# A deep interaction tower: GpSimd's add of 1024 columns as two of 512

**Trace summary.** One profiled execution on the slowest core, in us unless ns is written; L12 is line 12 of the kernel. 1 busy time (PEld: TensorE's weight loads), 2 busy tenths in 40 slices (PEclk: granted clock), 3 DMA queues, 4 the chain that ended last, 5 costly groups with the idle time before them and its releaser, 6 DMA issues.

```text
span 1066.4 us, 18878 instructions
## 1 busy us (share of the span) xinstructions
PE 919.6 (86%) x3692; PEld 688.8 (65%) x3692; DVE 978.1 (92%) x2512; ACT 724.3 (68%) x2349; POOL 788.0 (74%) x421
## 2 busy tenths in 40 slices
PE   0079889998988889888898879899899999999898
PEld 0057667776666667666676657666667778787673
DVE  3069999999999999999999999999999999999990
ACT  2057678886766668665776757777677878888661
POOL 7779867776867778777787777867767777777660
PEclk9999999999999999999999999999999999999998
DMA  4132111111111111011110111101111111111000
GB/s 160 22 96 52 49 48 41 46 46 42 29 36 49 49 39 40 22 49 49 49 41 19 39 49 49 49 24 30 45 47 47 47 47 47 47 47 47 1 1 0
DMA packets 34294, 46.20 MB, mean 43 GB/s; under 512 B 11329, under 2 KB 14145, under 8 KB 34146
## 3 DMA queue, kind: packets, MB, share of 16 engines
q1 hardware_dynamic: 30178, 43.89, 15.0%
q0 software_dynamic: 4096, 2.11, 1.2%
HBM read 6.10 MB, written 0.00 MB: 6 GB/s over the span
## 4 chain that ended last, share of the span: by engine, by line
PE 42%; DVE 35%; issue 17%; POOL 3%; DVEq 1%; SPq 1%; DMA 1%; ACT 0%; POOLq 0%
DVE acc_v L574 17%; PE bank L702 12%; PE bank L703 11%; PE bank L704 11%; DVE z L537 8%; DVE z_hi L260 4%; POOL rows L323 3%; DVE z_lo L260 2%; PE acc L687 2%; PE acc L688 1%; PE acc L689 1%; DVE cur_lo L543 1%; DVE acc_v L569 1%; SPq L301 1%; DVEq L573 1%
## 5 line engine op out<-in xcount | busy, mean ns | idle before, releaser
L351 POOL TENSOR_TENSOR acc_p<-acc_p,terms 128x1024 f32<-128x1024 f32 x223 | 568.6, 2550 | 204.9 <-ACT terms L475 201.6
L574 DVE SCALAR_TENSOR_TENSOR acc_v<-bank,scale,acc_v 128x128 f32<-128x128 f32 x1984 | 533.7, 337 | 7.9 <-PE bank L704 6.2
L475 ACT ACTIVATE terms<-bank,scale 128x128 f32<-128x128 f32 x1792 | 489.8, 396 | 69.9 <-PE bank L704 68.4
L702 PE MATMUL bank<-w_hi,cur_hi 128*128 128x512 f32 x1024 | 427.3, 417 | 82.4 <-DVE acc_v L574 80.8
L703 PE MATMUL bank<-w_lo,cur_hi 128*128 128x512 f32 x1024 | 414.4, 405 | 0.0
L704 PE MATMUL bank<-w_hi,cur_lo 128*128 128x512 f32 x1024 | 413.1, 403 | 0.0
L702 PEld LDWEIGHTS bank<-w_hi,cur_hi 128*128 128x128 f32 x1024 | 197.7, 193 | 164.1 <-DVE acc_v L574 118.4
L704 PEld LDWEIGHTS bank<-w_hi,cur_lo 128*128 128x128 f32 x1024 | 198.2, 194 | 48.5
L703 PEld LDWEIGHTS bank<-w_lo,cur_hi 128*128 128x128 f32 x1024 | 198.7, 194 | 41.7
L449 ACT ACTIVATE z_hi<-z 128x512 fp32r<-128x512 f32 x160 | 100.3, 634 | 168.2 <-DVE z L537 167.9
L537 DVE TENSOR_TENSOR z<-rolled,x_rep 128x512 f32<-128x512 f32 x160 | 176.8, 1120 | 37.3 <-DMA rolled<-x_rep 37.2
(11 more groups left out here) (54 smaller groups left out, 429.3 us busy)
## 6 DMA issues: line engine op xcount, KB each, us to landing
rolled<-x_rep SPq DMA_DIRECT2D x512, 64.0 KB, 2.0
rolled<-x_rep SPq DMA_DIRECT2D x32, 192.0 KB, 2.5
w<-in_w SPq DMA_DIRECT2D x1, 2048.0 KB, 10.4
rows<-in_tbl,ids_sb POOLq DMA_INDIRECT x64
w_top_sb<-in_w_top SPq DMA_DIRECT2D x2, 512.0 KB, 8.1
next_rows<-in_tbl,next_ids POOLq DMA_INDIRECT x64
w<-in_w_forth SPq DMA_DIRECT2D x1, 320.0 KB, 3.2
w_back<-in_w_back SPq DMA_DIRECT2D x1, 320.0 KB, 3.6
```

The costliest lines, as they stand in the source:

```text
L351: nc.gpsimd.tensor_tensor(acc4_p[:, par], acc4_p[:, par], terms[:, place], ALU.add).then_inc(s_added_p, 1)
L475: last = nc.scalar.activation(dest[:, c, hh], bank[:, N2 * hh:N2 * (hh + 1)], ACT.Copy, scale=scale[:, par, h, d:d + 1])
L574: nc.vector.scalar_tensor_tensor(out=total, in0=src, scalar=x_h, in1=total, op0=ALU.mult, op1=ALU.add).then_inc(s_added_v, 1)
L702: nc.tensor.matmul(bank[:], hi, w2_hi[:, g], start=True, stop=False)
```

**Starting point.**

- time, median of 3 runs: 1062.71 us (1061.85 to 1066.62)
- span of the profiled execution, beside its own time: 1066.4 us, 1066.62 us
- VectorE (DVE) busy: 978.1 us, 92%
- TensorE (PE) busy: 919.6 us, 86%
- GpSimd (POOL) busy: 788.0 us, 74%
- ScalarE (ACT) busy: 724.3 us, 68%
- GpSimd, line 351, 223 adds of 1024 columns: 568.6 us, mean 2550 ns; idle before them 204.9 us, 201.6 of it ended by ScalarE's terms
- TensorE idle before line 702: 82.4 us, 80.8 of it ended by VectorE's line 574
- chain that ended last: PE 42%, DVE 35%, issue 17%, POOL 3%

**Computes.**

```python
e = jnp.stack([tbl_f[ids[:, f]] for f in range(32)], axis=1)      # (512, 32, 32)
x0 = prev = e
for W in (filter_0, filter_1):                                    # to 128, to 128
    z = jnp.einsum('bhd,bmd->bhmd', x0, prev)
    z = z.reshape(b, h * m, d)
    cur = relu(jnp.einsum('bpd,pn->bnd', z, W[0]))
    prev = cur
    outs.append(cur)
z = jnp.sum(jnp.concatenate(outs, axis=1), axis=-1)
h = jnp.concatenate([z, dense_ctx], axis=1)
h = jnp.maximum(h @ W_top1 + b_top1, 0.0)
h = jnp.maximum(h @ W_top2 + b_top2, 0.0)
y = h @ W_top3
```

**Change tried.** GpSimd's add of a `terms` buffer is made in two instructions, one for each half of 512 columns. Each waits for ScalarE's signal for its own half, and, after the first add of a tile, for the previous add of the same half. The counts of the waits on `s_added_p` elsewhere are doubled.

```diff
             def add_terms(tile, par, g):
 
-                pool.wait_ge(s_terms, ED * (G * tile + g + 1))
-                if g > 1:
-                    pool.wait_ge(s_added_p, (G - 1) * tile + g - 1)
                 place = TERMS_AT[(G - 1) * par + g - 1]
-                nc.gpsimd.tensor_tensor(acc4_p[:, par], acc4_p[:, par], terms[:, place],
-                                        ALU.add).then_inc(s_added_p, 1)
+                for c in range(ED):
+                    pool.wait_ge(s_terms, ED * (G * tile + g) + c + 1)
+                    if g > 1:
+                        pool.wait_ge(s_added_p, ED * ((G - 1) * tile + g - 2) + c + 1)
+                    nc.gpsimd.tensor_tensor(acc4_p[:, par, c], acc4_p[:, par, c],
+                                            terms[:, place, c], ALU.add).then_inc(s_added_p, 1)
...
-                pool.wait_ge(s_added_p, (G - 1) * (tile + 1))
+                pool.wait_ge(s_added_p, ED * (G - 1) * (tile + 1))
...
-                        act.wait_ge(s_added_p, readers)
+                        act.wait_ge(s_added_p, ED * readers)
...
-                dve.wait_ge(s_added_p, (G - 1) * NT - 1)
+                dve.wait_ge(s_added_p, ED * ((G - 1) * NT - 1))
```

**Outcome.** The kernel now needs 10.2% more time.

The change made the kernel slower by a tenth: 1177.58 us (median of 4 runs, 1170.51 to 1179.01) against 1064.66 us, a ratio of 1.102 with a 95% interval of 1.097 to 1.107. That is 113 us more. TensorE's granted clock was 0.973 in the profile before and 0.978 in the one after, so it does not explain the loss.

The account below looks back on a forecast made before the run. VectorE, busy 92% of the span, was taken to bound the kernel. Of 124 us lost to GpSimd's adds about half, some 60 us, would go, two thirds of it, 40 us, counted: 1022 us, range 995 to 1056.

Parts of the forecast that it names:

- The limit: VectorE, busy 92% of the span, bounds the kernel; its SBUF-only operations take 2.88 us instead of 0.68 during GpSimd's 1024-column add.
- about half of the 124 us, some 60 us, goes: VectorE's loss at lines 537 and 260 halves if a waiting operation passes between GpSimd's two half adds.
- may start before ScalarE's second: GpSimd's first half add may start before ScalarE's second half; GpSimd's 205 us of waiting for ScalarE absorbs 0.35 us more.
- the prediction's own counter-case: GpSimd's second half add follows without letting VectorE in, or catches the second of each pair: 17 us more, 1080 us.
- usually the second of two operations waits: GpSimd usually gets in behind the first of two VectorE operations, and the second waits the whole add.
- The slower case that the prediction named: VectorE's wait stays, locked time grows 78 us, VectorE feels about a fifth: 17 us more, 1080 us; slower by over 0.5%: 0.08.
- The cap on the gain: TensorE's 82.4 us of waits for VectorE before the matmuls of line 702 set about the most that can be won.

**Why the prediction was wrong.**

The forecast was 1022 us, 40 us faster; the kernel took 1178 us, 113 us slower. Point by point:

The limit was read rightly. VectorE's operations with two operands in SBUF stand still while a GpSimd add runs, and VectorE sets the pace. Standing here is the time by which the products and the two forms of the low part exceed the 0.68 us that each takes alone. With the adds cut down to 32 columns it fell from 124 to 15 us and the kernel from 1062 to 923 us. The Trainium skill states the mechanism under "SBUF — State Buffer", section "SBUF: two separate sides": the two engines share a pair of ports, and whichever starts first keeps it for the whole instruction. With the single add the trace agrees: of these VectorE operations none was held of the 56 that had begun, no add running, less than 0.6 us ahead of an add, and the 1984 sums that read one input from PSUM took 329 to 353 ns. With the two pieces of the change it does not: 18 operations had begun so, and all 18 were held.

The step that failed is "about half of the 124 us, some 60 us, goes", on the ground that a shorter add holds VectorE for a shorter time. It halved the length of a wait and kept the number of waits. The number did not stay: 143 of 320 such VectorE operations were held before, 236 after, and the standing rose from 124 to 237 us. That growth of 113 us is as large as the whole loss.

The main cause is the earlier release of GpSimd's add: alone, without any cut, it cost 149 us. The prediction mentioned that the first half "may start before ScalarE's second" and counted it as room for GpSimd. But GpSimd was not short of time. Two runs separate the parts. With two pieces that both wait for the full block the kernel took 1.010 times the time of before (1.004 to 1.016). With one uncut add that starts at the first half it took 1.140 times (1.135 to 1.145), more than the change's 1.102.

How the earlier release costs shows in the operations that come first, singly or ahead of a second one, after VectorE's sums: they stood 40 us before and 153 us after, which is the whole growth, while the second of a pair stood 84 us before and after. About half of the growth, 52 us, is in the low part `z_lo` that now begins when an add is already running. Before, an add began while `z_lo` ran 29 times, and `z_lo` was not held then; it was held 54 times of 128. After, that happened once, and it was held 91 times. The other half, 54 us, is in the 18 operations (17 products, one `z_lo`) that began ahead of an add and yet stood through two pieces or more. This is the prediction's own counter-case, that the second half follows without letting VectorE in, but it needs the early release too: with late pieces 5 of 54 such operations were held, and with an early uncut add none of 6. Why these 18 were held is open.

The prediction's reading that usually the second of two operations waits holds by time, 84 of 124 us, but not by count: before, 95 of 187 first operations were held and 48 of 133 later ones.

The second error is smaller: cutting alone was to bring those 60 us, and it brought nothing. With the late start kept, the standing was 116 us instead of 124. The second operations did stand less, 55 us instead of 84. But first operations stood 61 us instead of 40, and of the small sums the one of GpSimd's totals, which often stood through both pieces, went from a mean of 1.08 to 1.99 us, 26 us in all, while the one of VectorE's totals lost 11 us.

The slower case that the prediction named, that the wait stays and the locked time grows, at 1080 us, comes near the time of this late variant (1078 us), but by luck: it put 17 us more on the standing, which fell by 8. It left out the early start too, which is why the range ended at 1056 us and its slower case fell 98 us short of the result.

The cap on the gain was also misread. TensorE's 82 us of waits before one line were taken as about the most that could be won; with the adds nearly empty 139 us were won, at a granted clock of 1.000 instead of 0.979. An engine's idle time before one group of instructions is not all the time that it loses.

**What to carry to other kernels.**

When two engines hold each other up, a wait for a third engine can be what keeps them apart: before releasing an instruction earlier, look in the timeline at what the other engine does at the new start, and ask who will now be first. Count how many operations will be held, not only how long each is held; here two short pieces that started early cost more than one long add that started late, 1178 against 1065 us. Do not count on a piece letting the other engine in: that has to be read from a trace. To size such a conflict, shrink the instruction that holds and keep its waits: one run of that kind showed 139 us here, where TensorE's idle time before its costliest line had shown 82.

**What was not expected of the hardware.**

A VectorE operation does not always get in between two GpSimd adds that follow each other. In the kernel after, near 713 us:

```profile
712.84 4.99 POOL L352 TENSOR_TENSOR acc_p<-acc_p,terms 128x512 f32<-128x512 f32 x4
...
713.10 5.01 DVE L270 SCALAR_TENSOR_TENSOR sum_p<-acc_p,sum_p 128x256 f32 x1
```

A sum that takes about 0.4 us alone stood through four adds, 5.01 us in all, while at 697.96 us `z_lo` got in after the first of two. Beginning ahead of the add did not help either. Near 701 us (the add's row holds both pieces):

```profile
701.56 3.38 DVE L538 TENSOR_TENSOR z<-rolled,x_rep 128x512 f32<-128x512 f32 x1
...
701.85 2.54 POOL L352 TENSOR_TENSOR acc_p<-acc_p,terms 128x512 f32<-128x512 f32 x2
```

The product began 0.29 us ahead of the first piece and ended 0.55 us after the second. In that trace 17 of the 62 products that came first after VectorE's sums from PSUM stood through two or more adds, and all 17 had begun 0.26 to 0.55 us ahead of the first of them; of the 124 `z_lo` that came first, one did. In the kernel before, 29 `z_lo` had begun 0.13 to 0.41 us ahead of a single add, and none was held. What decides it was not found.
